# Laying the adjacency matrix out in 4 MB groups of eight units, ordered by DMA queue

## The edit

The host packs adj otherwise, and the source of each adj load is addressed to match. The units are put in the order in which they are loaded, and eight at a time form a block of 4 MB. Within a block the first eight rows of all eight units come first, then rows 8 to 15 of all eight, and so on. The load of one unit so reads sixteen runs of 32 KB whose starts are 256 KB apart, where before it read 512 KB in one run. Everything else is as it was.

```diff
@@ -39,6 +39,8 @@
 RAW = 10
 HI = 5
 LO = 3
+QUEUES = 16
+TOGETHER = 8
 EPS = 1e-5
 X_LOADS = {0: (0, 1), 1: (1, 1), 3: (2, 2), 8: (4, 2), 15: (6, 2)}
 EVALS_AT, T_NEG_AT, COEF_AT, W_AT = 12, 22, 24, 100
@@ -138,6 +140,8 @@
 SPLIT = [u for u in range(END) if not is_whole(u)]
 NTH_SPLIT = {u: n for n, u in enumerate(SPLIT)}
 
+NAT_UNITS = [unit[2:] for unit in UNITS if unit[0] == SPECTRUM]
+T_UNITS = [unit[1:] for unit in UNITS if unit[0] == DIFFUSE and unit[1] > 0]
 LOADED = [u for u, unit in enumerate(UNITS) if unit[0] != MESSAGE and not is_own(u)]
 NTH_LOADED = {u: n for n, u in enumerate(LOADED)}
 
@@ -240,10 +244,20 @@
     return max([n + 1 for lane in IN_LANES for kind, n, _, end in lane if kind == "weights" and end < begin] + [0])
 
 
+def stored(adj, n):
+
+    return adj[n // TOGETHER, :, n % TOGETHER]
+
+
+def by_queue(units):
+
+    return np.ascontiguousarray(units.reshape(-1, TOGETHER, QUEUES, P // QUEUES, UNIT).swapaxes(1, 2))
+
+
 def build_program():
     nc = bass.Bass("TRN2", target_bir_lowering=False, dynamic_dma_scratch_size=256)
-    adj_nat = nc.dram_tensor("adj_nat", [STRIPS, TILES, P, UNIT], F32, kind="ExternalInput").ap()
-    adj_t = nc.dram_tensor("adj_t", [LAST, GROUPS, P, UNIT], F32, kind="ExternalInput").ap()
+    adj_nat = nc.dram_tensor("adj_nat", [len(NAT_UNITS) // TOGETHER, QUEUES, TOGETHER, P // QUEUES, UNIT], F32, kind="ExternalInput").ap()
+    adj_t = nc.dram_tensor("adj_t", [len(T_UNITS) // TOGETHER, QUEUES, TOGETHER, P // QUEUES, UNIT], F32, kind="ExternalInput").ap()
     x_in = nc.dram_tensor("x_in", [CHUNKS // 2, P, 2 * BLOCK, C], F32, kind="ExternalInput").ap()
     evals = nc.dram_tensor("evals", [P, TILES], F32, kind="ExternalInput").ap()
     t_in = nc.dram_tensor("t_in", [P, 1], F32, kind="ExternalInput").ap()
@@ -516,9 +530,9 @@
 
                         sp.wait_ge(own_turned, KEPT.index(before) + 1)
                 if kind == SPECTRUM:
-                    src = adj_nat[UNITS[u][3], UNITS[u][2]]
+                    src = stored(adj_nat, NAT_UNITS.index(UNITS[u][2:]))
                 else:
-                    src = adj_t[UNITS[u][1] - 1, UNITS[u][2]]
+                    src = stored(adj_t, T_UNITS.index(UNITS[u][1:]))
                 sp.dma_start(raw_of(u), src).then_inc(raw_here[n % RAW], 16)
 
             sp.wait_ge(out_added, 1)
@@ -904,13 +918,15 @@
 
         order = (np.arange(N) + core * ROWS) % N
         a = adj[order][:, order]
-        nat = a.reshape(TILES, P, STRIPS, UNIT).transpose(2, 0, 1, 3)
+        nat = a.reshape(TILES, P, STRIPS, UNIT)
+        nat = np.stack([nat[i, :, q] for i, q in NAT_UNITS])
 
         turned = a[ROWS:].reshape(LAST, ROWS, GROUPS, PIECES, P).transpose(0, 2, 4, 3, 1)\
             .reshape(LAST, GROUPS, P, UNIT)
+        turned = np.stack([turned[m - 1, g] for m, g in T_UNITS])
         in_maps.append({
-            "adj_nat": np.ascontiguousarray(nat),
-            "adj_t": np.ascontiguousarray(turned),
+            "adj_nat": by_queue(nat),
+            "adj_t": by_queue(turned),
             "x_in": np.ascontiguousarray(x[order].reshape(CHUNKS // 2, 2 * BLOCK, P, C).transpose(0, 2, 1, 3)),
             "evals": np.ascontiguousarray(evals[order].reshape(TILES, P).T),
             "t_in": t, "w_in": w, "b_in": b,
```

## The computation

```python
def _L0_gnn_ref(x, evals, evecs, t):        # evecs is adj
    x_spec = jnp.einsum('nk,nc->kc', evecs, x)
    coefs = jnp.exp(-evals * jnp.clip(t[0], 1e-08, None))[:, None]
    return jnp.einsum('nk,kc->nc', evecs, coefs * x_spec)

def _L1_gnn_ref(z, dist_matrix, W, B):      # dist_matrix is adj
    msg = z @ W + B
    sens = jnp.exp(-(1.0 / dist_matrix - 1.0) ** 2 / (2.0 * 0.5 * 0.5))
    return jnp.where(dist_matrix < 1.0, sens, 0.0) @ msg

h = jnp.maximum(_layernorm(x), 0.0)
x = x + _L0_gnn_ref(h, evals, adj, t)
h = jnp.maximum(_layernorm(x), 0.0)
x = x + _L1_gnn_ref(h, adj, W, B)
```

## Baseline

| | |
|---|---|
| time, median of 3 runs | 446.23 us (445.19 to 448.1) |
| the profiled execution | 446.22 us, span of the slowest core 444.7 us |
| spans of the 8 cores | 442.2 to 444.7 us |
| granted TensorE clock, by core | 0.994 to 1.0 of full speed |
| busy: TensorE, VectorE, ScalarE | 426.9, 361.5, 350.4 us |
| HBM read | 128.07 MB, 289 GB/s over the span |
| DMA packets | 36040 |

### One profiled run, no edit

How to read it: one execution, slowest core, us unless ns; L and a number is a source line. 1 busy time by engine, 2 the same in 40 slices (tenths; PEclk the granted TensorE clock), 3 DMA queues, 4 the chain that set the end, 5 groups by cost and what they waited for, 6 DMA issues and landing times.

```text
span 444.7 us, 7328 instructions; the slowest of 8 cores (442.2 to 444.7 us)
## 1 busy us (share of the span) xinstructions
PE 426.9 (96%) x1828; PEld 320.0 (72%) x1828; DVE 361.5 (81%) x524; ACT 350.4 (79%) x443; POOL 0.8 (0%) x8
## 2 busy tenths in 40 slices
PE   2899999999999999999999998999999999999996
PEld 2544567678888878888877776878877687786743
DVE  2553647898999989999989999999999989696321
ACT  2544657789999998999999998999999989486120
POOL 0000000000000000000000000000000000000000
PEclk9999999999999999999999999999999999999999
DMA  7999999999999999999999999999999999994000
GB/s 197 328 321 342 307 338 322 343 314 339 312 337 329 335 322 329 314 340 325 285 283 309 283 279 276 314 344 302 331 343 336 317 326 334 341 326 137 0 1 24
DMA packets 36040, 128.82 MB, mean 290 GB/s; under 512 B 4256, under 2 KB 4512, under 8 KB 36000
## 3 DMA queue, kind: packets, MB, share of 16 engines
q1 hardware_dynamic: 36000, 128.35, 89.2%
HBM read 128.07 MB, written 0.26 MB: 289 GB/s over the span
## 4 chain that ended last, share of the span: by engine, by line
PE 89%; DVE 4%; DMA 3%; issue 2%; SPq 1%; ACT 1%; DVEq 0%; ACTq 0%
PE ps L844 22%; PE ps L838 21%; PE ps L839 21%; PE ps L831 18%; PE ps L859 3%; DMA raw<-adj_nat 3%; PE ps L784 2%; PE ps L888 2%; DVE lo_slot L772 1%; DVE node_hi L772 1%; ACT hi L639 0%; DVE bn L653 0%; SPq L497 0%; DVE s_lo L772 0%; SPq L522 0%
## 5 line engine op out<-in xcount | busy, mean ns | idle before, releaser
L639 ACT ACTIVATE hi<-raw 128x1024 fp32r<-128x1024 f32 x209 | 214.1, 1051 | 37.6 <-DMA raw<-adj_nat 20.5
L838 PE MATMUL ps<-hi,s_hi 128*128 128x512 f32 x240 | 99.6, 415 | 0.0
L772 DVE TENSOR_TENSOR lo_slot<-raw,hi 128x1024 fp32r<-128x1024 f32 x71 | 87.1, 1227 | 10.4 <-ACT hi L639 7.3
L839 PE MATMUL ps<-hi,s_lo 128*128 128x512 f32 x240 | 93.7, 390 | 0.0
L838 PE MATMUL ps<-hi,node_hi 128*128 128x512 f32 x208 | 86.0, 413 | 0.0
L839 PE MATMUL ps<-hi,node_lo 128*128 128x512 f32 x208 | 81.2, 390 | 0.0
L839 PEld LDWEIGHTS ps<-hi,s_lo 128*128 128x128 f32 x240 | 45.2, 188 | 10.8 <-issue 2.4
L838 PEld LDWEIGHTS ps<-hi,s_hi 128*128 128x128 f32 x240 | 45.1, 188 | 10.8 <-issue 2.4
L772 DVE TENSOR_TENSOR node_lo<-raw,hi 128x1024 fp32r<-128x1024 f32 x35 | 43.2, 1233 | 9.2 <-PE ps L844 8.5
L838 PEld LDWEIGHTS ps<-hi,node_hi 128*128 128x128 f32 x208 | 39.1, 188 | 10.2 <-issue 2.8
L839 PEld LDWEIGHTS ps<-hi,node_lo 128*128 128x128 f32 x208 | 39.1, 188 | 9.5 <-issue 2.2
(11 more groups left out here) (77 smaller groups left out, 523.9 us busy)
## 6 DMA issues: line engine op xcount, KB each, us to landing
raw<-adj_nat SPq DMA_DIRECT2D x128, 512.0 KB, 11.2
raw<-adj_t SPq DMA_DIRECT2D x112, 512.0 KB, 9.0
x<-x_in SPq DMA_DIRECT2D x3, 512.0 KB, 11.8
x<-x_in SPq DMA_DIRECT2D x2, 256.0 KB, 6.1
out<-x SPq DMA_DIRECT2D x1, 256.0 KB, 2.0
w_sb<-w_in SPq DMA_DIRECT2D x1, 64.0 KB, 7.5
b_sb<-b_in SPq DMA_DIRECT2D x1, 64.0 KB, 10.4
ev_sb<-evals SPq DMA_DIRECT2D x1, 16.0 KB, 8.6
```

Source lines behind the costliest of these rows:

```text
L639: nc.scalar.activation(hi_of(u), source(u), ACT.Copy).then_inc(hi_done, 1)
L772: nc.vector.tensor_tensor(lo_of(u), source(u), hi_of(u).bitcast(F32), ALU.subtract).then_inc(lo_done, 1)
L838: nc.tensor.matmul(ps[:, bank, :], still_hi[:, tile, :], moving, start=first, stop=False)
L839: nc.tensor.matmul(ps[:, bank, :], still_lo[:, tile, :], moving, start=False, stop=False)
```

## Measured

The edit cost 20.1% of the run time.

With the change the kernel takes 542.7 us (median of 4 runs, 536.52 to 551.87) against 446.62 us before (4 runs, 445.19 to 448.1). The ratio is 1.2013, with a 95% interval of 1.1968 to 1.2058. The profiled execution took 537.63 us, and its slowest core spans 536.1 us.

What follows compares the result with a forecast made beforehand. TensorE was taken to bound the kernel, the DMA queue just behind. Faster transfers gave 444 us at best; the rival's 20 us less 8 us of slack gave 458; the forecast was 446 us, not an explicit sum, range 442 to 457.

Steps and rivals of the forecast that it cites:

- The change moves addresses only: Loads of adj: bytes, packets, order, buffers and waits stay; only memory's answer to sixteen streams 256 KB apart can differ.
- The rival: Loads of adj: streams at a large power of two share memory parts, packets 5% longer, 458 us; chance less than a third.
- The price of slower transfers: DMA queue of adj loads: 2% slower is hidden, each per cent beyond that costs 4 us.
- 8 us of slack: Between 210 and 300 us the DMA engines moved 298 GB/s where 328 was possible, leaving 8 us to spare.
- TensorE stood just ahead of the queue: TensorE computes 426.9 of 444.7 us; DMA engines just behind, busy 0.96 to 1.00 from 16 to 400 us.
- 2 us at most: Whole kernel: the most that faster transfers could gain, giving 444 us.
- 0.6 us: First 16 us: gain if transfers take 5% off the one wait of 11.2 us that sets the start.
- half of 4.2 us: ScalarE between 80 and 230 us: perhaps half of its 4.2 us of waits for adj could be gained.
- The chances: Whole kernel: faster by over 1% 0.10, within 1% 0.61, slower by over 1% 0.29.

## Afterwards

### Why the prediction was wrong

**The main cause.** The changed source is handed to the DMA as sixteen pieces of eight rows, and with that outermost count the sixteen DMA engines move 253 to 265 GB/s in place of 298 to 328. The loads had about 8 us to spare against TensorE; now TensorE waits for them, and the chain of waits has passed from TensorE (89% of the span before) to the transfers (64%). With 32 pieces of four rows in place of sixteen of eight, in a layout that spreads a unit over the same 4 MB, the kernel took 447.23 us beside 449.84 us of the kernel before; with sixteen pieces and units that lie by themselves as before the change, but for 4 KB unread behind each piece, it took 548.41 us beside 447.46 us. The distances in memory are not the cause: with rows eight apart still 256 KB apart, but read in one regular step over 128 rows, the kernel took 446.51 us, 0.998 of the time before (0.996 to 1.0). In a unit of 128 rows the number of pieces and their length change together, so no run tells the count of sixteen from the length of eight rows.

**"The change moves addresses only" is the step that failed.** The prediction held that bytes, packets, order, buffers and waits stay and that only memory's answer to other addresses can differ. Bytes and packets did stay, 36000 packets and 128.35 MB. But the source that could be read as one step of 128 rows became sixteen pieces of eight, and the instruction changed with it: SyncE issues one in 537 ns, before in 328. That number was the first sign in the trace after. The diff shows the new form as well: the indexing returns 16 x 8 rows, which do not lie behind each other. The addresses that the prediction priced cost nothing: the new form with nearly the old addresses took 548.41 us, new addresses in the old form 446.51 us.

**The long issue is a sign, not the cause.** 240 loads at 537 ns are 129 us of a span of 536 us, and with 32 pieces the issue stayed at 535 ns while the time came back.

**Why a count of sixteen is slow stays an explanation, not a finding.** If the pieces are dealt out evenly, a source of sixteen gives each of the sixteen engines one piece, eight neighbouring partitions of the buffer; with 32 pieces, an engine's share can be two groups from different places. The packets would fit engines that get into each other's way: of the 4 KB packets 90% take 204 to 298 ns where most took 159, and with 32 pieces most take 159 again. No run tells a limit at the reading end (pieces of 32 KB) from one at the writing end (eight neighbouring partitions). The Trainium skill, "DMA: Bandwidth & Descriptors", section "The descriptor swizzle", has each engine of a 128-partition transfer write two groups of four partitions, 32 apart, which share one port of the buffer. By the port table of the Trainium skill, "SBUF — State Buffer", section "Door 1: The DMA port swizzle", eight neighbouring partitions lie on two ports, so that two engines with such shares would meet at each. No run here shows which engine writes which partition.

**The rival was the wrong one, and its size too small.** The prediction's way to a slower time was that streams a large power of two apart meet in memory, with packets 5% longer and 458 us; no row or run gave the 5%. Packets became 28% longer on the slowest core (0.226 against 0.176 us on average). Padding each stream by 4 KB, which breaks the power of two, left the time at 538.79 us (four runs, 520.84 to 553.08), and by 32 KB at 550.81 us; streams 64 KB apart took 553.1 us. The Trainium skill, "DMA: Bandwidth & Descriptors", section "Latency and other measured facts", lists slower copies between HBM tensors at row pitches of 512 KiB and larger powers of two, and a cure of 4 KiB at a pitch of 4 MiB. Here, with streams 256 KB apart, 4 KB did not bring the time back. Rows 32 KB apart ran at 321 GB/s between 16 and 400 us, the rate of the kernel before.

**The price of slower transfers was about right.** 128.35 MB at the 258 GB/s that the slowest core got between 16 and 400 us take 497 us, 106 us more than the 391 us at 328. Less the 8 us of slack that the prediction read from the stretch of 210 to 300 us, that gives 98 us; the spans differ by 91.4 us. That TensorE stood just ahead of the queue, with little to win and much to lose, was read rightly, though the gain of "2 us at most" was added up wrongly: 0.6 us and half of 4.2 us make 2.7. The chances were set by a wrong idea of what could make the queue slower.

### What to carry to other kernels

A new layout in memory also changes the form of the access: look at the steps and counts that the load is left with, and take a changed issue time per DMA (here 328 to 537 ns) as the sign that the instruction is another one; whether it is slower, the rate must tell, as 32 pieces kept the long issue and lost no time. For loads into 128 partitions as here, avoid a source of sixteen pieces of eight rows: 32 pieces of four rows (447.23 us) and one step over 128 rows (446.51 us) ran at full rate, and counts between sixteen and 32 were not tried. To find out whether a layout or its form costs, change one at a time: the same distances with one step, and the same pieces without the distances.

### What the runs showed that was not expected

The slow form is not slow all the time. In the profiled execution the cores end between 496.1 and 536.1 us, where before they ended within 2.5 us of each other, and one core's rate falls within a few us. Core 7, three neighbouring stretches:

```profile
200.00:245.00 45.00, 42.39 (x200) 33.10 (x200) 40.72 (x39) 40.89 (x45) 0.00 (x0) 1.00 1.03 313
245.00:260.00 15.00, 14.43 (x64) 11.63 (x63) 14.16 (x14) 15.00 (x18) 0.00 (x0) 1.00 1.03 288
260.00:300.00 40.00, 38.08 (x163) 28.11 (x162) 36.42 (x48) 31.34 (x36) 0.00 (x0) 1.00 1.04 249
```

Loads of the same form run at 313 GB/s and then at 249, with the DMA engines busy throughout. Why the rate falls is open; no run tried it.

The issue time follows the form apart from the rate: 328 ns for one step over 128 rows, also with rows 32 KB apart; 368 ns for two steps with an outermost count of 128; 534 to 539 ns at the least where the source's outermost count (16, 32 or 256) is not the buffer's 128. Only the count of sixteen was slow in transfer (249 to 258 GB/s between 16 and 400 us on the slowest cores); the others moved 309 to 321.
